# Pairing the shares of the second layer's products: two shares at every second place, in place of one share at each of eight places

**Profile.** One profiled execution on the slowest core, in us unless ns is written; L12 is line 12 of the kernel. 1 busy time (PEld: TensorE's weight loads), 2 busy tenths in 40 slices (PEclk: granted clock), 3 DMA queues, 4 the chain that ended last, 5 costly groups with the idle time before them and its releaser, 6 DMA issues.

```text
span 598.1 us, 12421 instructions
## 1 busy us (share of the span) xinstructions
PE 570.2 (95%) x5320; PEld 164.7 (28%) x5320; DVE 531.1 (89%) x516; ACT 300.5 (50%) x221; POOL 402.9 (67%) x421
## 2 busy tenths in 40 slices
PE   2898998999999999999999999999999999999967
PEld 0332222222222222222322222232222222222323
DVE  5999998989999988799999998799999998799951
ACT  3463899899917920299916920099921100000011
POOL 6777777777777777777777777777777777740000
PEclk9999999999999999999999999999999999999987
DMA  7495111101121121111121111110101111100000
GB/s 233 132 298 146 48 22 43 49 14 49 14 53 14 14 50 14 14 14 49 14 52 15 14 50 14 14 16 13 14 15 18 13 14 14 15 10 1 0 1 1
DMA packets 19751, 23.80 MB, mean 40 GB/s; under 512 B 8801, under 2 KB 16433, under 8 KB 19441
## 3 DMA queue, kind: packets, MB, share of 16 engines
q0 software_dynamic: 13344, 6.90, 8.5%
q1 hardware_dynamic: 6224, 16.00, 8.4%
q10 hardware_dynamic: 128, 0.11, 0.1%
HBM read 23.03 MB, written 0.07 MB: 39 GB/s over the span
## 4 chain that ended last, share of the span: by engine, by line
PE 75%; ACT 7%; issue 6%; POOL 5%; DVE 5%; DMA 1%; DVEq 0%; SPq 0%; ACTq 0%
PE t_ps L639 28%; PE h_ps L656 25%; PE side_ps L624 10%; POOL x_rows L280 5%; DVE u L496 5%; PE side_ps L690 4%; PE t_ps L646 3%; ACT hot L368 3%; ACT hot L371 3%; PE t_ps L755 2%; PE side_ps L687 2%; DMA x_rows<-in_table,index 1%; DMA base<-in_base_rows 0%; PE t_ps L746 0%; PE side_ps L664 0%
## 5 line engine op out<-in xcount | busy, mean ns | idle before, releaser
L496 DVE TENSOR_TENSOR u<-t_ps,x_cols 128x1024 f32<-128x1024 f32 x400 | 465.1, 1215 | 40.6 <-PE t_ps L639 36.7
L280 POOL DMA_INDIRECT x_rows<-in_table,index x416 | 402.0, 966 | 128.6 <-issue 126.5
L639 PE MATMUL t_ps<-x_cols,w_sb 32*128 32x512 f32 x1440 | 226.3, 640 | 2.6 <-ACT x_cols L349 1.3
L656 PE MATMUL h_ps<-u,dw 128*16 128x512 f32 x1600 | 212.8, 595 | 0.2
L368 ACT ACTIVATE hot<-wide,iota_sb 128x2048 bf16<-128x2048 f16 x66 | 131.4, 1991 | 16.2 <-PE side_ps L624 14.3
L371 ACT ACTIVATE hot<-hot 128x2048 bf16<-128x2048 bf16 x66 | 126.1, 1911 | 2.1
L639 PEld LDWEIGHTS t_ps<-x_cols,w_sb 32*128 32x128 f32 x1440 | 70.9, 182 | 162.0 <-DVE u L496 81.9
L624 PE MATMUL side_ps<-hot,parts 128*32 128x512 bf16 x1392 | 94.6, 390 | 15.3 <-DVE hot L535 11.5
L656 PEld LDWEIGHTS h_ps<-u,dw 128*16 128x16 f32 x1600 | 38.1, 95 | 97.7 <-issue 60.9
L624 PEld LDWEIGHTS side_ps<-hot,parts 128*32 128x32 bf16 x1392 | 29.6, 97 | 104.7 <-issue 59.0
L411 ACT ACTIVATE hid<-side_ps,b_sb 128x512 f32<-128x512 f32 x6 | 4.1, 688 | 70.5 <-PE side_ps L690 70.5
(11 more groups left out here) (47 smaller groups left out, 73.3 us busy)
## 6 DMA issues: line engine op xcount, KB each, us to landing
wide<-wide_scratch SPq DMA_DIRECT2D x14, 512.0 KB
x_rows<-in_table,index POOLq DMA_INDIRECT x416, 2.4
x_rows<-in_pick_tables SPq DMA_DIRECT2D x3, 512.0 KB, 5.3
dw<-in_dense_w SPq DMA_DIRECT2D x4, 336.0 KB
w_sb<-in_w_pairs SPq DMA_DIRECT2D x1, 1216.0 KB, 19.3
w_sb<-in_w_pairs SPq DMA_DIRECT2D x1, 960.0 KB, 16.4
w_sb<-in_w_pairs SPq DMA_DIRECT2D x1, 704.0 KB, 10.6
x_rows<-in_pick_tables SPq DMA_DIRECT2D x1, 640.0 KB
```

Source lines behind the costliest of these rows:

```text
L280: pool.indirect_dma_start(x_rows[:, ring_of(c, s), n, :], None, table, bass.IndirectOffsetOnAxis(ap=index[:, j, c, n:n + 1], axis=0),).the ...
L496: nc.vector.tensor_tensor(u[:, n % U_RING], t_ps[:, n % T_RING], x_cols[:, g:g + 1, :].to_broadcast([128, 2, CB]), ALU.mult).then_inc(u_ok, 1)
L639: last = nc.tensor.matmul(t_ps[:, n % T_RING, i, :], w_sb[rows, at:at + ROW], x_cols[rows, x_of(c, a), :], start=True, stop=True)
L656: last = nc.tensor.matmul(h_ps[32 * r:32 * r + DENSE, :], dw[:, 4 * p + r, :], u[:, n % U_RING, i, :], start=p == 0, stop=p == NP - 1)
```

**Starting point.**

| | before |
|---|---|
| median of three runs | 601.14 us |
| the profiled execution's own time | 599.94 us |
| its span | 598.1 us |
| TensorE matmul busy | 570.2 us (95%) |
| VectorE busy | 531.1 us (89%) |
| ScalarE busy | 300.5 us (50%) |
| second layer's products (L690), chunks 1 to 3 | 48 passes, 27.0 us |
| granted TensorE clock | 0.99 of full |

**Reference program.**

```python
e = jnp.stack([tbl_0[ids[:, 0]], ..., tbl_39[ids[:, 39]]], axis=1)   # 2048 x 40 x 32
xi, xj = e[:, idx_i, :], e[:, idx_j, :]                              # 780 pairs
t = jnp.einsum('bpe,pef->bpf', xi, W)
p = jnp.einsum('bpf,bpf->bp', t, xj)
h = p @ dense_w + dense_b                                            # 16 wide
z = (h - mu) * jax.lax.rsqrt(var + LN_EPS) * gamma + beta
h = jnp.concatenate([z, dense_ctx], axis=1)                          # 32 wide
h = jnp.maximum(h @ W_top1 + b_top1, 0.0)                            # 512 wide
h = jnp.maximum(h @ W_top2 + b_top2, 0.0)                            # 256 wide
y = h @ W_top3
```

**Modification.** Each of the two outputs of the second layer still takes four shares. Before, they stand behind pairs 20, 21, 22, 23 and 24, 25, 26, 27. After, two stand behind pair 20 and two behind 22, two behind 24 and two behind 26; pairs 21, 23, 25 and 27 have no side work. The loop over places is rewritten so that one place can hold several shares. ScalarE's step for an output, which goes by the last place of the output, stands at 22 and 26 in place of 23 and 27. The last chunk's perceptron, behind the last pair, is not touched.

```diff
-MLP_PLACES = ((3,), (4,), (16,), (17,), (18,), (19,), (20, 21, 22, 23), (24, 25, 26, 27), (28,))
+MLP_PLACES = ((3,), (4,), (16,), (17,), (18,), (19,), (20, 20, 22, 22), (24, 24, 26, 26), (28,))
...
                         for n, places in enumerate(MLP_PLACES):
-                            if p in places:
-                                if p == places[0]:
-                                    side_free(("mlp", c - 1, n))
-                                mlp_step(c - 1, n, side_ps[:, :], places.index(p), len(places))
+                            if p == places[0]:
+                                side_free(("mlp", c - 1, n))
+                            for share, place in enumerate(places):
+                                if p == place:
+                                    mlp_step(c - 1, n, side_ps[:, :], share, len(places))
```

**Predicted.** TensorE was taken to bound the changed stage. Two pairs take 6.02 + 0.42 = 6.44 us against 6.22; 12 x 0.22 = 2.6 us, taken as 2.2, gives 603.3 us, range 600.6 to 604.6 us.

**After the run.** About level: a run takes 0.42% more time than it did.

The kernel after takes 602.82 us against 600.87 (medians of 22 runs each). The ratio is 1.0042, with a 95% interval of 1.0029 to 1.0055: 2.5 us slower (1.7 to 3.3).

What follows compares the result with a forecast made beforehand.

Steps and rivals of the forecast that it cites:

- TensorE sets the pace in the changed stage: Behind pairs 20 to 27 of chunks 1 to 3, TensorE works 3.11 us a pair without gap; VectorE idles 0.75 us.
- Joining two shares saves about 0.20 us: On TensorE, two shares together take about 1.92 us in place of 2.12, bringing two pairs from 6.22 to 6.02 us.
- The pair that loses its share makes the next one wait: Second half of the next pair's products waits about 0.30 us for VectorE's multiplication, costing 0.42 us.
- The size: Over chunks 1 to 3, 12 x 0.22 = 2.6 us slower, taken as 2.2 us, for 603.3 us.
- a like wait in the trace before: Products of pair 30, kernel before: multiplication ends 0.27 us after their start; they span 1.53 us, not 1.14, losing 0.39.
- The other side: In the changed stage, second half's wait hides behind first half's passes; 12 x 0.20 us come off, 598.7 us; chance of faster 0.13.

**Why the prediction was right.**

The forecast was 603.3 us, slower; 602.82 was measured. Its steps in turn:

**TensorE sets the pace in the changed stage.** Right. Before the change a pair took 3.11 us there, with TensorE busy throughout and VectorE idle for 0.75 us. Cutting four of VectorE's multiplications per chunk to half their columns in the kernel before moved nothing: 601.02 us against 601.06.

**Joining two shares saves about 0.20 us.** Right: a double share took 1.91 us where two single ones took 2.12. On "TensorEngine Tiling (Array Packing)", section "Key Properties", the Trainium skill says that changing the tiling mode drains TensorE. The traces agree in that such a change has a price, though they do not show the drain itself: a share of 128 rows between products of 32 rows and sums of 16 columns cost 1.06 us, one more in a run 0.85 to 0.86.

**The pair that loses its share makes the next one wait.** Right. This is the main cause of the slowdown. With no share in between, TensorE came back to the products 2.05 us after those of the pair before, while VectorE had the first half multiplied only after 2.40 us, and the ring of three halves lets the second half of the products start no sooner. These products then took 1.46 us in place of 1.07. Two pairs, one with a double share and one with none, took 6.41 us in place of 6.22. With that multiplication cut to half its columns the wait was gone, two pairs took 6.02 us, and the kernel took 598.36 us, 0.36% below the kernel before. With the same cut at the pairs that carry the double share, where nothing waits for it, the kernel took 603.64 us, 0.47% above.

**The size.** Right, in part by luck. A wait was taken to cost 0.42 us and cost 0.39; two pairs were put at +0.22 us and measured +0.19. The wait's length was put at 0.30 us and is 0.40. It was worked out from half of the 2.36 us that two multiplications take, but the two overlap, and one takes 1.23. The cost came out nearly right all the same, because it was read off a like wait in the trace before, whose length was misread in the same way, at 0.27 us in place of 0.40.

The total was taken as 2.2 us, some 0.73 a chunk, below twelve times 0.22 because the first two pairs of a chunk meet no wait. They met none, but four waits came in each chunk even so, the last in the products of pair 28: in chunk 3 TensorE lost 0.76 us, four times 0.19. In chunks 1 and 2 it lost 0.97 and 0.96. What the forecast left out there is that VectorE makes a one-hot tile for the next picks (0.75 us) behind pair 27. Before, it did so inside its idle time of 0.75 us; after, pair 27 has no share, VectorE has no idle time behind it, and the tile pushes the multiplications of pair 28 back, so that the products of pair 29 wait as well. This is read from the timelines; no run takes the tile away. So a cost put too high made up in part for a deduction that did not hold and a tile that was left out: 2.2 us were forecast, and the three chunks lost 0.97 + 0.96 + 0.76 = 2.69 us in these two traces, 2.5 us in the ratio of all runs.

**The other side.** The strongest way to a faster kernel was that the wait would hide behind the first half's passes, for 598.7 us. It did not hide. The kernel with the wait taken away, at 598.36 us, shows that this price was the right one for that case.

**What to carry to other kernels.**

Side work between two steps of a producer and a consumer does more than fill the producer's time: it gives the consumer time to free the ring. Before gathering it into larger lumps to save changeovers (switches from one kind of product to another), work out the bare period of a step without it (here 2.05 us) and compare that with the delay after which the ring comes free (here 2.40 us). Where the bare period is the shorter, each emptied step costs a wait, and idle time gathered elsewhere does not pay it back while the ring stays as short as it is here. Whether a deeper ring would change that was not run.

**What the runs showed of the hardware that was not expected.**

A wait that held back only half of a run of small products cost its full length. The first half started at once, the second 0.40 us later, and the run lost 0.39 us: from the second half's start to TensorE's next start are 1.06 us for four passes, as much as the 1.07 us that all eight take when they start together. The four products stand on different groups of 32 rows and run beside one another, so half of them alone save nothing, and the wait does not hide behind the first half. In "TensorE: Matmul & The Clock Gate", section "Why this matters for your kernels", the Trainium skill says that products sliced onto distinct groups of rows run concurrently; the trace agrees, with eight passes of 0.64 us each in 1.07 us.

A multiplication cut to half its elements was not half as long: 0.69 us in place of 1.21 (128x512 and 128x1024 on VectorE).
